# Row maxima added to the scores by one fp32 matmul per bank instead of two bf16 matmuls

## What was changed

The stages `hi` and `lo` and the tile of the two bf16 parts are gone. `fold` waits for the maximum itself and adds it by one fp32 matmul per bank, where there were two in bf16. The order lists of all engines are new: the `keep` stages go from 73 to 10, they name a bank and can use the score or prelude banks too, and the other stages stand in a different interleaving.

```diff
-            def max_high(u):
-                dve.wait_ge(s_max, u.k + 1)
-
-                wait(dve, s_fold, quantised_to(u.k - 2))
-
-                dve.tensor_scalar(mhl[:, u.k % 2, 0, :].rearrange("p (b h) -> p b h", h=QH), nm[:, u.k % 2, :, 0:QH],
-                                  ROUND512, ROUND512, ALU.add, ALU.subtract).then_inc(s_hi, 1)
-
-            def max_low(u):
-                dve.wait_ge(s_hi, quantised_to(u.k))
-                hi, lo = (mhl[:, u.k % 2, part, 0:HU].rearrange("p (b h) -> p b h", h=QH) for part in range(2))
-                dve.tensor_tensor(lo, nm[:, u.k % 2, 0:2, 0:QH], hi, ALU.subtract).then_inc(s_lo, 1)
...
             def fold(u):
 
                 bank = 2 * (u.k % 2)
-                pe.wait_ge(s_lo, quantised_to(u.k))
+                pe.wait_ge(s_max, u.k + 1)
                 for j in range(2):
-                    for part in range(2):
-                        m = mhl[:, u.k % 2, part, QH * j:QH * j + QH]
-                        last = pe.matmul(S[:, bank + j, 0:QH * u.keys], identb[:, :],
-                                         m.unsqueeze(2).to_broadcast([P, QH, u.keys]),
-                                         start=False, stop=part == 1, skip_group_check=True)
+                    last = pe.matmul(S[:, bank + j, 0:QH * u.keys], ident[:, :],
+                                     nm[:, u.k % 2, j, 0:QH].unsqueeze(2).to_broadcast([P, QH, u.keys]),
+                                     start=False, stop=True, skip_group_check=True)
                 last.then_inc(s_fold, 1)
...
-            def keep_clock(q):
-
-                bank_read(q // 2 - 1, q % 2)
-                pe.matmul(pT[:, QH * P * (q % 2):QH * P * (q % 2 + 1)], identb[:, :], zeros_b[:, :], start=True, stop=True)
+                s_reader[4 + j] = transposes_read(u, j)
+
+            def keep_clock(bank):
+
+                if bank == 6:
+                    wait(pe, *pre_reader)
+                    target = pre[:, :]
+                elif bank >= 4:
+                    wait(pe, *s_reader[bank])
+                    target = pT[:, QH * P * (bank - 4):QH * P * (bank - 3)]
+                else:
+                    wait(pe, *s_reader[bank])
+                    target = S[:, bank, :]
+                pe.matmul(target, identb[:, :], zeros_b[:, :], start=True, stop=True)
```

The head of TensorE's list, up to the first `fold`:

```diff
-TENSOR_ORDER = """keep 0 0 0 0 0 0 0
-T a1.0
-keep 0
+TENSOR_ORDER = """T a1.0
+keep 4
 proj a1.0
-keep 0 0 0 0 0
+keep 1 1 5
 val a1.0
-keep 0 0 0
 T a1.2
-S 0
+S 0 1
 proj a1.2
-S 1
-keep 0 0 0
+fold 0
 val a1.2
-fold 0
-T c2
 fold 1
 S 2
+T c2
```

More of the change, by code:

```diff
@@ L27 @@
 ROUND = 1.5 * 2.0 ** 23
-ROUND512 = ROUND * 512
 QMIN, QMAX, PMAX = -128.0, 127.0, 255.0
@@ L46 @@
            ("L1_xattn_Wq", "L1_xattn_Wkv", "L1_xattn_Wproj"))
-TENSOR_ORDER = """keep 0 0 0 0 0 0 0
-T a1.0
-keep 0
+TENSOR_ORDER = """T a1.0
+keep 4
 proj a1.0
-keep 0 0 0 0 0
+keep 1 1 5
 val a1.0
-keep 0 0 0
 T a1.2
-S 0
+S 0 1
 proj a1.2
-S 1
-keep 0 0 0
+fold 0
 val a1.2
-fold 0
-T c2
 fold 1
 S 2
+T c2
+S 3
 proj c2
-keep 0 0 0
+fold 2 3
+pT 0
+S 4
+pT 1
 val c2
[L73 to L79, removed]
-pv 0
-keep 3 3
-pT 3
-fold 4
+fold 4
+pT 2 3
+pv 0
 S 5
@@ L86 @@
 pv 1
-keep 5 5
+fold 5
+pT 5
+S 6
 projout 0
[L89 to L93, removed]
+S 7
+pT 6 7
+fold 6
 T a2.0
-pv 2
-S 7
+pv 2 3
+pT 8
+projout 1
+pT 9
 proj a2.0
[L98 to L102, removed]
-T c3
-pT 8 9
-projout 1
-fold 7
+fold 7
+T c3
+S 8 9
+pT 10 11
+pv 4
 proj c3
-S 8
-pT 10 11
+fold 8
+pv 5
 val c3
-S 9
-pv 4
+projout 2
 T a2.1
-pv 5
-pT 12
+fold 9
 proj a2.1
[L117 to L122, removed]
+pT 12 13
+S 10 11
 pT 14 15
-S 11
+T a2.2
+pv 6
 fold 10
-pv 6 7
-T a2.2
-keep 16 16
+pv 7
+pT 16 17
 projout 3
@@ L131 @@
 fold 11
-pT 16
-keep 17
-pT 17
 S 12
-keep 18
 pT 18
+fold 12
 T a2.3
-pv 8
[L140 to L143, removed]
+S 13
+pT 19
+proj a2.3
+pv 8
+keep 4
 pT 20
+fold 13
 pv 9
 pT 21
-fold 13
+S 14
 projout 4
-S 14
 pT 22
+S 15
+pT 23
 pv 10
-keep 23
-pT 23
-S 15
 fold 14
@@ L157 @@
 pv 11
-keep 25
+pT 25
 T f1.0
-keep 25 25
-pT 25
+projout 5
 fold 15
-hidden f1.0.0
-projout 5
+hidden f1.0.0 f1.0.1 f1.0.2
 pT 26
-hidden f1.0.1 f1.0.2
+pv 12
+hidden f1.0.3
 pT 27
[L168 to L173, removed]
+ffout f1.0.0
+pT 28 29
+ffout f1.0.1
 pv 13
-ffout f1.0.3
+ffout f1.0.2 f1.0.3
 pT 30
@@ L178 @@
 pT 31
+hidden f1.1.0 f1.1.1 f1.1.2
 projout 6
-hidden f1.1.0 f1.1.1 f1.1.2 f1.1.3
+hidden f1.1.3
+pv 14
 ffout f1.1.0 f1.1.1 f1.1.2 f1.1.3
-pv 14
+pv 15
 T a3.0
-pv 15
-keep 32
+projout 7
 proj a3.0
-projout 7
+keep 5
 S 16
+keep 4 4
 T a3.1
+proj a3.1
 S 17
-proj a3.1
-keep 32 32 32 32
+keep 1
+S 18
+keep 6
 T f1.2
[L194 to L200, removed]
-S 19
+S 19
+hidden f1.2.0
+pT 32 33
+hidden f1.2.1 f1.2.2 f1.2.3
+ffout f1.2.0 f1.2.1 f1.2.2 f1.2.3
 pT 34 35
-pv 16 17
+pv 16
+pT 36
+pv 17
 T a3.2
+pT 37
+proj a3.2
 projout 8
-keep 36
-proj a3.2
-keep 36 36
 S 20
-pT 36
+pT 38
 S 21
-pT 37
-S 22
-pT 38
 pv 18
 pT 39
-S 23
-keep 40 40
-pT 40
+S 22 23
 pv 19
-pT 41
 projout 9
-keep 42 42 42
-pT 42
-keep 43
+keep 5
+pT 40 41 42 43
 pv 20
-pT 43 44 45
+T f2.0
 pv 21
-pT 46
-T f2.0
+pT 44
+hidden f2.0.0
+pT 45 46
+hidden f2.0.1
 projout 10
 pT 47
[L233 to L236, removed]
 hidden f2.0.2
+pv 22 23
+ffout f2.0.0
 projout 11
-ffout f2.0.0
 hidden f2.0.3
 ffout f2.0.1 f2.0.2 f2.0.3
-keep 48 48 48 48
 T f2.2
[L244 to L248, removed]
+hidden f2.2.0 f2.2.1 f2.2.2 f2.2.3
+ffout f2.2.0 f2.2.1 f2.2.2 f2.2.3"""
 VECTOR_ORDER = """stats a1.0
@@ L252 @@
 stats a1.2
+normed a1.2
 const 0
-normed a1.2
 quant a1.0
 keys a1.0
+max 0
 qval a1.0
-max 0
-hi 0
-lo 0
 max 1
 quant a1.2
-hi 1
-lo 1
-qval a1.2
[L266 to L278, removed]
+keys a1.2
+sums 0
+ri 0
+max 2
+rr 0
+max 3
+sums 1
+ri 1
+xd 0
+rr 1
+qval a1.2
 quant c2
-lo 3
 xd 1
@@ L283 @@
 sums 2
-hi 4
 ri 2
-lo 4
 rr 2
-keys c2
 xd 2
 sums 3
+keys c2
 max 5
+qval c2
 ri 3
-hi 5
-res 0
-rr 3
-lo 5
-stats a2.0
-max 6
+rr 3
 xd 3
 sums 4
+max 6
+res 0
+ri 4
+rr 4
+stats a2.0
+sums 5
 normed a2.0
-ri 4
+xd 4
 stats c3
-rr 4
-hi 6
-lo 6
+ri 5
 max 7
+rr 5
+sums 6
+xd 5
 normed c3
[L309 to L315, removed]
 quant a2.0
 res 1
-stats a2.1
-sums 6
 ri 6
 rr 6
+stats a2.1
 max 8
@@ L324 @@
 normed a2.1
-hi 8
+max 9
 sums 7
[L327 to L330, removed]
 ri 7
-lo 9
 rr 7
 res 2
+sums 8
+xd 7
+ri 8
+rr 8
+stats a2.2
 quant a2.1
-xd 7
-stats a2.2
+normed a2.2
 max 10
-hi 10
-lo 10
-normed a2.2
-max 11
[L343 to L350, removed]
+xd 8
+sums 9
+ri 9
+rr 9
+xd 9
+max 11
 res 3
-rr 9
 stats a2.3
 quant a2.2
+max 12
+normed a2.3
 sums 10
-xd 9
-normed a2.3
-max 12
 ri 10
-hi 12
 rr 10
-lo 12
 xd 10
+max 13
 sums 11
-max 13
 ri 11
-hi 13
 rr 11
-lo 13
+quant a2.3
 xd 11
-quant a2.3
+max 14
+res 4
+stats f1.0
 sums 12
-res 4
-max 14
 ri 12
-hi 14
-lo 14
 rr 12
-stats f1.0
 xd 12
+sums 13
+normed f1.0
+ri 13
+rr 13
 max 15
[L382 to L388, removed]
 sums 14
 ri 14
+xd 13
 res 5
+stats f1.1
 rr 14
+sums 15
 xd 14
-stats f1.1
-sums 15
 gate f1.0.0
@@ L399 @@
 rr 15
-gate f1.0.2
 xd 15
-gate f1.0.3
+gate f1.0.2 f1.0.3
 normed f1.1
@@ L406 @@
 gate f1.1.0
+res 6
+gate f1.1.1
 normed a3.0
-res 6
-gate f1.1.1 f1.1.2 f1.1.3
+gate f1.1.2 f1.1.3
 ffres f1.1
 stats a3.1
+res 7
 normed a3.1
-res 7
 stats f1.2
@@ L417 @@
 normed f1.2
-max 17
-shift 17
+max 17 18
+shift 17 18
 sums 16
 rr 16
+sums 17
+rr 17
+max 19
+shift 19
 gate f1.2.0
-sums 17
-gate f1.2.1 f1.2.2 f1.2.3
+sums 18
 copyE 16
-rr 17
-max 18
-shift 18
+gate f1.2.1
+rr 18
+gate f1.2.2 f1.2.3
 ffres f1.2
 stats a3.2
-max 19
 copyE 17
 normed a3.2
-shift 19
-sums 18
-rr 18
+sums 19
+copyE 18
+rr 19
 res 8
-sums 19
-rr 19
 max 20
@@ L442 @@
 max 21
-copyE 18
 shift 21
+copyE 19
 sums 20
@@ L447 @@
 rr 20
+max 23
+sums 21
+res 9
+rr 21
+stats f2.0
 shift 22
[L449 to L452, removed]
+copyE 20
 shift 23
+normed f2.0
 sums 22
-copyE 20
 rr 22
-res 9
-stats f2.0
+copyE 21
 sums 23
 rr 23
-copyE 21
-normed f2.0
 copyE 22
@@ L467 @@
 stats f2.2
+ffres f2.0
 normed f2.2
-ffres f2.0 f2.2"""
+ffres f2.2"""
 SCALAR_ORDER = """hT a1.0
@@ L475 @@
 y a1.2
+exp 0
 yv a1.2
-exp 0
+exp 1
 hT c2
-exp 1
 y c2
-yv c2
 xa 0
 exp 2
-relu 0
 xa 1
-relu 1
 exp 3
-relu 2
+relu 0 1 2 3
 xa 2
-relu 3
+yv c2
 exp 4
@@ L493 @@
 relu 4
+exp 5
 xa 3
[L495 to L499, removed]
+relu 5 6
 xa 4
@@ L503 @@
 oT 1
+relu 8
+hT a2.0
+y a2.0
+relu 9
+xa 5
+exp 7
 hT c3
[L505 to L508, removed]
-y c3
-relu 10 11
+xa 6
+relu 10 11
+y c3
+exp 8
+oT 2
 yv c3
-xa 6
 hT a2.1
-oT 2
+xa 7
+y a2.1
 relu 12
[L516 to L519, removed]
 exp 9
-relu 14 15
-exp 10
+relu 13 14
+xa 8
+relu 15
 oT 3
 hT a2.2
-xa 8
+exp 10
 y a2.2
-relu 16
+relu 16 17
 xa 9
-relu 17
 exp 11
@@ L532 @@
 hT a2.3
-relu 19
 xa 10
 exp 12
+relu 19
 y a2.3
+xa 11
 oT 4
 relu 20
-xa 11
+exp 13
 relu 21
-exp 13
-relu 22
 xa 12
-relu 23
+relu 22 23
 exp 14
+oT 5
 relu 24
+xa 13
 hT f1.0
-oT 5
-xa 13
 relu 25
@@ L552 @@
 gelu f1.0.0
+relu 26
+gelu f1.0.1
 xa 14
-gelu f1.0.1
-relu 26
```

(103 more changed lines are left out.)

## The program it belongs to

```python
def _attn(x, ctx, ...):                       # 16 heads of 8 channels
    q, k, v = x @ wq, ctx @ wk, ctx @ wv      # split into heads
    sim = einsum('bhid,bhjd->bhij', _fq(q, dq, 128.0, 8), _fq(k, dk, 128.0, 8)) * SCALE
    attn = softmax(sim, axis=-1)
    out = einsum('bhij,bhjd->bhid', _fq(attn, dw, 0.0, 8), _fq(v, dv, 128.0, 8))
    return out @ wo + bo

h1 = _ln(x, ln1_g, ln1_b)
x = _attn(h1, h1, a1...) + x                  # layer 0: 128 keys
h2 = _ln(x, ln2_g, ln2_b)
x = _attn(h2, context, a2...) + x             # layer 1: 77 keys
h3 = _ln(x, ln3_g, ln3_b)
a, g = split(h3 @ ff_w1 + ff_b1, 2)
x = a * gelu(g) @ ff_w2 + ff_b2 + x
# second block: the same without quantisation (layer 2: 77 keys), and a plain MLP
```

## Where the time went without the edit

| | before |
|---|---|
| time, median of 3 runs | 141.27 us (140.62 to 141.43) |
| the profiled execution's own time | 140.65 us |
| its span on the slowest core | 137.7 us |
| PE busy | 122.9 us (89%), 895 instructions |
| DVE busy | 105.4 us (77%), 323 instructions |
| ACT busy | 92.6 us (67%), 192 instructions |
| POOL busy | 81.2 us (59%), 181 instructions |

### Its profile

One profiled execution on the slowest core, in us unless ns is written; L12 is line 12 of the kernel. 1 busy time (PEld: TensorE's weight loads), 2 busy tenths in 40 slices (PEclk: granted clock), 3 DMA queues, 4 the chain that ended last, 5 costly groups with the idle time before them and its releaser, 6 DMA issues.

```text
span 137.7 us, 2968 instructions; the slowest of 8 cores (135.4 to 137.7 us)
## 1 busy us (share of the span) xinstructions
PE 122.9 (89%) x895; PEld 79.7 (58%) x895; DVE 105.4 (77%) x323; ACT 92.6 (67%) x192; POOL 81.2 (59%) x181
## 2 busy tenths in 40 slices
PE   0799899988886997999899999999998998999992
PEld 0245345444443674667668887558774655777681
DVE  5665799999999999999998936874996997831401
ACT  2213466976666998879889956399658697865260
POOL 7422009795858697889878951655356676920400
PEclk9999999999999999999999999999999999999999
DMA  2578500000000000000000000000000000000011
GB/s 94 139 135 269 194 0 2 0 0 5 0 5 0 5 0 0 2 0 5 0 0 5 0 2 0 2 0 5 0 2 0 5 0 0 0 5 0 0 38 38
DMA packets 3629, 3.30 MB, mean 24 GB/s; under 512 B 491, under 2 KB 2847, under 8 KB 3615
## 3 DMA queue, kind: packets, MB, share of 16 engines
q1 hardware_dynamic: 3039, 2.52, 6.4%
q10 hardware_dynamic: 576, 0.61, 1.9%
HBM read 2.86 MB, written 0.26 MB: 23 GB/s over the span
## 4 chain that ended last, share of the span: by engine, by line
PE 47%; DVE 29%; issue 12%; POOL 6%; ACT 3%; POOLq 0%; DVEq 0%; ACTq 0%
PE probsT L1455 9%; PE probsT L1448 8%; DVE exp L1185 5%; PE scores_or_hidden L1418 5%; PE out L1479 5%; PE prelude L1517 4%; DVE neg_max L1127 4%; DVE sums L1158 4%; PE scores_or_hidden L1496 4%; POOL exp L1009 3%; DVE normed L1079 3%; PE prelude L1383 2%; PE prelude L1372 2%; PE scores_or_hidden L1498 2%; DVE neg_max_parts L1142 2%
## 5 line engine op out<-in xcount | busy, mean ns | idle before, releaser
L1009 POOL TENSOR_SCALAR exp<-exp,inv_sums_dw 128x77 f32<-128x77 f32 (+1 forms) x96 | 32.4, 355 | 6.8 <-DVE inv_sums_dw L1178 3.5
L1001 POOL TENSOR_TENSOR half_sums<-exp 128x312 f32<-128x312 f32 (+1 forms) x24 | 23.7, 987 | 16.0 <-ACT exp L1300 10.4
L1448 PE MATMUL probsT<-ident,exp 128*77 128x128 f32 (+1 forms) x192 | 29.0, 279 | 2.5 <-issue 1.0
L1455 PE MATMUL probsT<-zeros,identb 128*128 128x512 bf16 x73 | 23.4, 425 | 4.6 <-DVE head_of_channel L1023 4.2
L1448 PEld LDWEIGHTS probsT<-ident,exp 128*77 128x77 f32 (+1 forms) x192 | 21.5, 145 | 10.1 <-issue 6.2
L1127 DVE TENSOR_REDUCE neg_max<-scores_or_hidden 128x8 f32<-128x616 f32 (+1 forms) x24 | 22.3, 928 | 0.9 <-PE scores_or_hidden L1418 0.7
L1320 ACT ACTIVATE z_intT<-probsT,flip_c 128x512 bf16<-128x512 f32 (+1 forms) x32 | 21.5, 681 | 2.0 <-PE probsT L1448 1.9
L1310 ACT ACTIVATE exp<-exp,inv_sums_dw 128x77 f32<-128x77 f32 (+1 forms) x56 | 17.1, 361 | 3.6 <-DVE inv_sums_dw L1175 2.1
L1300 ACT ACTIVATE exp<-scores_or_hidden,c_scores 128x1024 f32<-128x1024 f32 (+1 forms) x16 | 15.1, 941 | 1.7 <-PE scores_or_hidden L1431 1.6
L1255 ACT ACTIVATE normedT<-prelude,columns 128x128 f32<-128x128 f32 (+2 forms) x15 | 7.6, 508 | 12.1 <-PE prelude L1372 11.6
L1158 DVE TENSOR_REDUCE sums<-half_sums 128x8 f32<-128x312 f32 (+1 forms) x24 | 12.8, 531 | 2.2 <-POOL half_sums L1001 2.2
(11 more groups left out here) (91 smaller groups left out, 214.5 us busy)
## 6 DMA issues: line engine op xcount, KB each, us to landing
w_att<-in_w_att SPq DMA_DIRECT2D x2, 256.0 KB, 9.7
ff_w<-in_ff_w SPq DMA_DIRECT2D x1, 512.0 KB, 11.2
mlp_w<-in_mlp_w SPq DMA_DIRECT2D x2, 256.0 KB, 11.5
rows<-in_rows ACTq DMA_DIRECT2D x1, 320.0 KB, 10.0
w_att<-in_w_att ACTq DMA_DIRECT2D x1, 256.0 KB, 3.6
x<-in_x SPq DMA_DIRECT2D x2, 128.0 KB, 3.7
ff_w<-in_ff_w SPq DMA_DIRECT2D x1, 256.0 KB, 12.4
out_x<-x SPq DMA_DIRECT2D x2, 128.0 KB, 1.8
```

Source lines behind the costliest of these rows:

```text
L1001: pool.tensor_tensor(halves[:, u.k % 2, :, 0:ne // 2], e[:, :, 0:ne // 2], e[:, :, ne // 2:ne], ALU.add).then_inc(s_half, 1)
L1009: last = pool.tensor_scalar(e, e, rr[:, u.k % 2, h:h + 1], rounding(u), ALU.mult, ALU.add)
L1448: last = pe.transpose(pT[0:u.keys, h * P:(h + 1) * P], E[u.layer > 0][:, u.k % RING, h, 0:u.keys], ident[:, :])
L1455: pe.matmul(pT[:, QH * P * (q % 2):QH * P * (q % 2 + 1)], identb[:, :], zeros_b[:, :], start=True, stop=True)
```

## A guess before measuring

It took VectorE to bound the quantised attention (48.5 of 50 us), then TensorE at 47.3. That stretch ending 0.5 to 2 us later, 0.5 to 1.5 us lost at the start and up to 1 us regained accompanied 142.3 us, range 138.5 to 146.

## Measured

New time over old: 1.0824, so slower.

The changed kernel takes 153.13 us (median of 4 runs, 151.89 to 155.38), the kernel before 141.14 us in the same comparison. The ratio is 1.0824, with a 95% interval of 1.0749 to 1.0899: 12 us slower. The ratios in this document compare undisturbed runs alone, so they can differ a little from the quotient of two medians.

A forecast was written before the change was run, and what follows sets the result against it.

The forecast's parts named there:

- slower is the likelier side: Whole kernel: slower by over 0.5% had chance 0.50, faster by over 0.5% 0.34, within 0.5% 0.16.
- The price of the fp32 matmul: Quantised attention, TensorE: fp32 folds take 1.7 us (512 columns) and about 1.0 us (308), adding near 9 us.
- The bound moves from VectorE to TensorE: Quantised attention, 18 to 68 us: VectorE falls from 48.5 to about 42 us, TensorE goes from 44.7 to 47.3.
- One reading: Quantised attention, VectorE: the splitting operations removed were put at about 6.7 us of 7.7 us in all.
- The stretch ends 0.5 to 2 us later: Quantised attention, 18 to 68 us: its end was expected 0.5 to 2 us later than before the change.
- My sum: TensorE, quantised attention: 44.7 less 6.6 of keep matmuls plus 9.2 for folds, 47.3 us needed in 50.
- the wait from maximum to exp: Quantised attention: grows by 0.83 - 0.48 = 0.35 us a unit.
- Filler that stood where TensorE would wait: Quantised attention: 22 keep matmuls, about 6.6 us, give way, having mostly stood where TensorE would wait.
- up to 1 us back for its missing filler: Float part, changed in order alone: fewer keep matmuls may give back up to 1 us.
- At the start the clock may stay low for longer, 0.5 to 1.5 us: Before the first scores: 4 keep stages instead of 16 may keep TensorE slow; projections and first fold pay 0.5-1.5 us.

## Afterwards

### Why the prediction was wrong

**The kernel got 12.0 us slower, and the measured outcome has three causes.** Two of them are of about the same size. One is a line of GpSimd's new list: the bias addition of the first batch, which waits for a transfer until 12.3 us, was put ahead of a reciprocal root that the first scores need. With those two swapped back, the time fell from 153.1 to 147.7 us, by 5.4 us (by 3.6 us when the two ratios to the kernel before are compared). The other is the fp32 matmul: put alone into the kernel before, with its order and all of its filler matmuls, it took 145.5 us against 140.6, which is 4.9 us. The clock is third: 22 filler matmuls of zeros put back round the first and the last stage took the kernel with the swapped line from 147.7 to 146.2 us. That leaves it within 0.7 us of the fp32 matmul in the old order, though a dip of the clock where the edit changed nothing differs between the two runs, so a part of the 1.5 us may not be the filler's. On the slowest cores, of the 13.6 us by which the span grew, 5.7 us lie ahead of the first exp of the quantised attention, 4.9 us between its first and last exp, and 3.0 us behind.

These shares depend on each other. With the bf16 matmuls and the splits on VectorE back in the new lists the kernel took 156.4 us, not less than 153.1, and the slowest core's granted clock had a mean of 0.88 in the quantised attention.

The rest of the new order costs little. In the profile with the swapped line, the two cores whose mean clock was 1.00 took 141.2 and 141.6 us, and the fastest core with the fp32 matmul in the old order took 140.6 us; what lies between these cores and the 146.0 us of the slowest goes with a clock of 0.952.

**That slower is the likelier side, with a chance of 0.50: right, and for a part of the reason.** The predicted 142.3 us was 11 us short, and 153.1 us lies far outside 138.5 to 146 us. The line of GpSimd's list was no part of that reason.

**The price of the fp32 matmul: right.** I took 1.7 us for adding the maxima to a unit with 512 columns a bank and 1.0 us with 308, from an fp32 matmul in the feed-forward. They took 1.72 and 1.04 us.

**The bound moves from VectorE to TensorE: right.** With the fp32 matmul in the old order, VectorE with or without its splits made no difference (145.6 and 145.5 us). With the splits struck and bf16 kept, the time fell from 140.8 to 138.5 us, so before the change VectorE's work, or the wait for it, did cost time. One reading was a little off: of the 16 pairs of splits 13 lie between 18 and 68 us, and they took 6.0 us and not 6.7.

**"The stretch ends 0.5 to 2 us later": the term was mis-sized.** From the first to the last quantised exp the changed kernel took 4.9 us more, and the fp32 matmul alone 4.0 us more. My sum gave TensorE 47.3 us of needed work in a stretch of 50 us and took that for a height that it can run at. Over all 16 units, 55.4 us before, the same sum comes to 52.5 us (50.05 us busy, less 7.90 us of filler, and 10.36 us more for the maxima). The changed kernel showed TensorE busy for 55.1 us, of which 0.4 us are filler, and took 60.3 us to get through it. So the sum was 2 us short in busy time, which is in part modelled, and TensorE then ran at 91% and not at 95%. What holds it at 91% was not tested. The prediction also had the wait from maximum to exp longer by 0.35 us a unit. That wait is not the price in the old order: with the splits kept, which lengthens it further, the fp32 matmul took the same 145.6 us.

**"Filler that stood where TensorE would wait": right for the middle, wrong for the end.** With nearly all of the filler gone from the quantised attention, its clock stayed at 1.00. I gave the float part up to 1 us back for its missing filler. It lost 3.0 us instead, and that goes with the clock: on the two cores of full clock with the swapped line this part took 64.2 us, against 63.8 us before and 66.8 us in the changed kernel. In the last stage, that starts after some 2 us in which TensorE waits, the granted clock was 0.70 from 143.0 to 148.7 us, against 1.00 from 131.0 to 135.1 us before. With 7 filler matmuls back there it was 1.00.

**"At the start the clock may stay low for longer, 0.5 to 1.5 us": the wrong mechanism.** That TensorE runs at half speed at first was right, by the durations (0.43 us for a filler matmul and 0.22 us a little later). But with the GpSimd line mended and 15 filler matmuls still missing, the first exp came at 17.5 to 19.1 us over the eight cores, and with them at 17.5 to 18.9 us. The half clock that the changed kernel had later, 0.50 from 15.0 to 21.4 us, followed a 4.52 us wait and went away with it.

**The step that failed most is one that the prediction did not have.** It put a price on TensorE's new list and none on the lists of the other engines at the start. I read TensorE's list in the diff and not GpSimd's. The diff showed `bias a1.0` moved ahead of `rstd a1.2`, and the profile before had the needed number: GpSimd idle for 3.3 us until the rows had landed, with the addition starting at 12.32 us in the trace, when the second reciprocal root had long run at 8.35 us. In the new order that root could not run before about 13 us, so a delay of some 4.9 us could have been read off. VectorE's new list, with the second normalisation ahead of the constants, passed it on to ScalarE and TensorE: the first scaling started at 15.20 instead of 10.89 us.

### What to carry to other kernels

When order lists of in-order engines are laid out anew, look in each list for a stage that waits for a late transfer and ask what now stands behind it that did not need it. When work moves from the fullest engine to the next one, add the work to that engine and ask how full it can get: here it was 91% busy, and the sum had taken 95% for free. The 7.7 us taken from VectorE were worth 2.3 us by themselves, and nothing once TensorE had got 11 us more. A filler that holds the clock is judged by the waits round it: its absence did no harm beside dense fp32 matmuls, and 22 of them put back at the two ends came with 1.5 us less, where only those round the short last stage, behind a wait, showed an effect. And as the time is that of the slowest core, a dip of the clock on one core counts in full; look at all eight before a microsecond is put down to an edit.

### What the runs showed of the hardware

The granted clock fell and rose with what TensorE had done before. In the changed kernel's slowest core TensorE was idle for 4.52 us before 16.27 us, the clock was 0.50 from 15.0 to 21.4 us, and it was 1.00 again from 25.0 us on. The same projection took 1.22 us at 0.50 and 0.61 us at full clock.

The column of the granted clock is not to be trusted ahead of its first change. In the kernel before it stands at 1.00 from 0 to 13 us, where a bf16 matmul of 512 columns took 0.43 us against 0.22 us later. In core 2 of the changed kernel it stands at 1.00 from 13 to 25 us, and that projection took 1.22 us as well. The durations decide.

A lighter load can go with a lower clock. With the bf16 matmuls and the splits in the new lists the clock was 0.88 between the first and the last quantised exp, which lay 63.7 us apart; with the fp32 matmuls, that take about twice as long, it was 1.00 and they lay 59.5 us apart. On another core the clock was 0.97 and they lay 62.2 us apart, so only a part of that difference can be the clock's.

With all 8 cores at work and TensorE busy for 58.5 of 59.4 us in the old order, the granted clock stayed at 1.00.
